# Attention scores from plain fp32 products of Q and K, two heads at a time, in a fused attention and Mamba layer

**Profiler page.** How to read it: one execution, slowest core, us unless ns; L and a number is a source line. 1 busy time by engine, 2 the same in 40 slices (tenths; PEclk the granted TensorE clock), 3 DMA queues, 4 the chain that set the end, 5 groups by cost and what they waited for, 6 DMA issues and landing times. The chain is left out here.

```text
span 1365.5 us, 22247 instructions
## 1 busy us (share of the span) xinstructions
PE 1165.6 (85%) x6797; PEld 830.6 (61%) x6797; DVE 825.0 (60%) x2332; ACT 711.8 (52%) x1972; POOL 563.5 (41%) x932
## 2 busy tenths in 40 slices
PE   7999898978989789988999799897899979997545
PEld 6666665666656656666566666566666756665223
DVE  3554679437783577645886277844777458753542
ACT  3665575626655376445756266463665447552301
POOL 2232545426252354334553263523634345533432
PEclk9999999999999999999999999999999999999566
DMA  4000000000000000000000000000000000000000
GB/s 135 1 2 1 8 1 1 1 17 1 0 1 1 18 1 1 0 9 10 1 1 1 17 1 1 1 1 17 1 0 1 1 17 1 1 0 9 0 1 8
DMA packets 12978, 10.01 MB, mean 7 GB/s; under 512 B 2218, under 2 KB 11712, under 8 KB 12864
## 3 DMA queue, kind: packets, MB, share of 16 engines
q1 hardware_dynamic: 12048, 7.47, 1.8%
q10 hardware_dynamic: 816, 1.05, 0.2%
HBM read 6.42 MB, written 2.10 MB: 6 GB/s over the span
## 5 line engine op out<-in xcount | busy, mean ns | idle before, releaser
L755 ACT ACTIVATE Pr<-Sm,nb 128x128 f32<-128x128 f32 (+3 forms) x512 | 286.6, 560 | 312.8 <-DVE nb L932 312.5
L932 DVE CUSTOM_DVE_ANT_0 Sm<-psS,mask 128x128 f32<-128x128 f32 (+3 forms) x512 | 242.0, 483 | 243.6 <-PE psS L401 241.3
L1177 POOL TENSOR_TENSOR Gl<-G,Gh 128x512 fp32r<-128x512 f32 x120 | 158.9, 1324 | 404.0 <-DVE Gh L923 265.4
L399 PE MATMUL psS<-hTh,Gh 128*128 128x128 f32 (+3 forms) x512 | 211.5, 413 | 84.2 <-issue 43.1
L475 PE MATMUL psT<-eye_row,Pr 128*128 128x128 f32 x1280 | 207.4, 277 | 10.6 <-ACT PT L764 10.6
L399 PEld LDWEIGHTS psS<-hTh,Gh 128*128 128x128 f32 x512 | 100.3, 196 | 169.5 <-issue 117.0
L505 PE MATMUL psO<-PT,V 128*64 128x512 f32 (+3 forms) x1024 | 185.6, 464 | 0.8 <-issue 0.8
L475 PEld LDWEIGHTS psT<-eye_row,Pr 128*128 128x128 f32 x1280 | 159.8, 143 | 42.0 <-ACT PT L764 17.5
L401 PE MATMUL psS<-hTh,Gl 128*128 128x128 f32 (+3 forms) x512 | 169.0, 330 | 0.0
L400 PE MATMUL psS<-hTl,Gh 128*128 128x128 f32 (+3 forms) x512 | 168.5, 329 | 0.0
L764 ACT COPY PT<-psT 128x128 f32<-128x128 f32 (+2 forms) x384 | 135.9, 358 | 0.9 <-PE psT L475 0.7
(11 more groups left out here) (184 smaller groups left out, 1954.5 us busy)
## 6 DMA issues: line engine op xcount, KB each, us to landing
xin<-in_x SPq DMA_DIRECT2D x8, 256.0 KB, 3.0
out<-x SPq DMA_DIRECT2D x8, 256.0 KB, 2.2
PT<-in_wq_t SPq DMA_DIRECT2D x1, 512.0 KB, 3.7
PT<-in_wk_t ACTq DMA_DIRECT2D x1, 512.0 KB, 5.4
PT<-in_wv SPq DMA_DIRECT2D x1, 512.0 KB, 6.7
wo<-in_wo SPq DMA_DIRECT2D x1, 512.0 KB, 7.4
w<-in_w SPq DMA_DIRECT2D x2, 256.0 KB
win_t<-in_win_t SPq DMA_DIRECT2D x1, 386.0 KB
```

What stands on the lines that cost most here:

```text
L399: nc.tensor.matmul(ps, lh, rh, start=True, stop=False)
L755: nc.scalar.activation(Pr[h % 2][:, TRI_AT[t]:TRI_AT[t] + w], Sm[n % 3][:, 0:w], ACT.Exp, bias=nb[:, n:n + 1], scale=-1.0, accum_out=den[: ...
L932: nc.vector.tensor_tensor_reduce(out=Sm[n % 3][:, 0:w], in0=psS[use_of(h, t) % 2][:, bank_at(t):bank_at(t) + w], in1=mask[:, TOK - w:TOK], ...
L1177: nc.gpsimd.tensor_tensor(Gl[h % 2][:], G[:], Gh[h % 2][:].bitcast(F32), ALU.subtract).then_inc(s["gl_ready"], 1)
```

**Starting point.**

| what | value |
| --- | --- |
| median of 3 runs | 1369.76 us (1367.1 to 1370.07) |
| the profiled execution | span 1365.5 us |
| TensorE busy | 1165.6 us, 85% |
| VectorE busy | 825.0 us, 60% |
| ScalarE busy | 711.8 us, 52% |
| GpSimd busy | 563.5 us, 41% |
| the probabilities' exponentials (ScalarE, 512) | 286.6 us |
| mask and maximum (VectorE, 512) | 242.0 us |
| score passes (TensorE, 3 x 512) | 211.5, 168.5 and 169.0 us |
| Gl (GpSimd, 120) | 158.9 us |

**Reference program.**

```python
qkv = jnp.einsum('bse,ehd->bshd', x, qkv_w) + qkv_b
q, k, v = jnp.split(qkv, 3, axis=-1)
logits = jnp.einsum('bqhd,bkhd->bhqk', q, k)
logits = logits / jnp.sqrt(jnp.asarray(q.shape[-1], logits.dtype))
logits = jnp.where(mask, logits, _large_negative_number(logits.dtype))   # causal
probs = jax.nn.softmax(logits, axis=-1)
attn = jnp.einsum('bhqk,bkhd->bqhd', probs, v)
return jnp.einsum('bqhd,hde->bqe', attn, out_w) + out_b
```

**Modification.** The setup no longer multiplies query and key weights; it splits each into a high and a low fp32r part. Per pair of heads Q and K are projected, 128 rows each (two heads of 64), in three fp32r passes like G, and ScalarE copies them out with their biases. The scores are one plain fp32 product over 64 rows per tile and head; head 0 of the pair lies in rows 0 to 63 and writes bank psS0, head 1 in rows 64 to 127 and writes psS1. Gh and Gl, the cast on VectorE and the subtraction on GpSimd are gone. The slots are now laid out by pair (8 slots) and no longer by head (4 slots); VectorE copies the widest transposed tile of each head as before, and some slots of the tail and the front move.

```diff
-                def scores(u):
-                    h, tiles = tiles_of(u)
-                    if u >= 2:
-                        before, read = tiles_of(u - 2)
-                        pe.wait_ge(s["sm_ready"], NT * before + read[-1] + 1)
-                    if tiles[0] == 0 and h >= 1:
-                        pe.wait_ge(s["gh_ready"], h)
-                        pe.wait_ge(s["gl_ready"], h)
-                    for t in tiles:
+                def scores(p, u):
+
+                    if u == 0:
+                        if p >= 1:
+                            pe.wait_ge(s["sm_ready"], 8 * p)
+                            pe.wait_ge(s["qk_evac"], 2 * p)
+                    else:
+                        pe.wait_ge(s["sm_ready"], 8 * p + 2 * UNITS[u][0])
+                    for t in UNITS[u]:
                         w = tile_cols(t)
-                        q = slice(P * t, P * t + P)
-                        last = three_passes(psS[u % 2][:, bank_at(t):bank_at(t) + w], (Gh[h % 2][:, q], Gl[h % 2][:, q]),
-                                            (hTh[:, 0:w], hTl[:, 0:w]))
+                        for hh in range(2):
+                            half = slice(HD * hh, HD * hh + HD)
+                            last = nc.tensor.matmul(psS[hh][:, bank_at(t):bank_at(t) + w], Q[p % 2][half, P * t:P * t + P],
+                                                    K[p % 2][half, 0:w], start=True, stop=True)
                     last.then_inc(s["s_full"], 1)
...
-                def project_g(h):
...
-                    three_passes(psG[:], (mh[:, h, :], ml[:, h, :]), (hTh[:], hTl[:])).then_inc(s["g_full"], 1)
+                def project_qk(p, wh, wl):
+
+                    free_g()
+                    in_g["qk"] += 1
+                    cols = slice(P * p, P * p + P)
+                    three_passes(psG[:], (wh[:, cols], wl[:, cols]), (hTh[:], hTl[:])).then_inc(s["qk_full"], 1)
...
-                    nc.scalar.activation(G[:], psG[:], ACT.Identity, bias=cq[:, h:h + 1]).then_inc(s["g_evac"], 1)
+                    nc.scalar.activation(dst[p % 2][:], psG[:], ACT.Identity, bias=bias[:, p:p + 1]).then_inc(s["qk_evac"], 1)
...
-                    nc.vector.tensor_copy(Gh[h % 2][:], G[:]).then_inc(s["gh_ready"], 1)
...
-                    nc.gpsimd.tensor_tensor(Gl[h % 2][:], G[:], Gh[h % 2][:].bitcast(F32),
-                                            ALU.subtract).then_inc(s["gl_ready"], 1)
...
-        PAIR_AT = dict(invert=6, spread=6, turn_r=11, copy_r=11, attend=(10, 11, 12, 13), normalise=14)
+        S_AT = (0, 3, 5)
+        MASK_AT = (0, 0, 1, 1, 3, 4, 6, 7)
+        EXP_AT = (0, 0, 1, 1, 4, 4, 6, 7)
+        TURN_AT = (4, 7, 10)
+        COPY_A = (5, 5, 6, 6, 8, 9)
+        COPY_D = (11, 12)
+        Q_AT, K_AT = 1, 3
+        PAIR_AT = dict(invert=9, spread=9, turn_r=11, copy_r=11, attend=(13, 13, 14, 15), normalise=16)
```

More of the change, by code:

```diff
@@ L64, in tile_cols, with unit_of @@
     return P * (t + 1)
[L68 to L78, removed]
+UNITS = ((0, 1), (2,), (3,))
+def unit_of(t):
+    return max(t - 1, 0)
+ORDER = tuple((t, hh) for t in range(NT) for hh in range(2))
 def bank_at(t):
@@ L108, in layer @@
         PT = [sb(f"PT{i}", [P, NT, TOK]) for i in range(4)]
-        wq_t = PT[0][:, 0:2, :].rearrange("p a (b e) -> p (a b) e", e=P)
-        wk_t = PT[0][:, 2:4, :].rearrange("p a (b e) -> p (a b) e", e=P)
+        wq = PT[0][:, 0:2, :].rearrange("p a c -> p (a c)")
+        wk = PT[0][:, 2:4, :].rearrange("p a c -> p (a c)")
         wv = PT[1][:, 0:2, :].rearrange("p a c -> p (a c)")
         wo = sb("wo", [P, PAIRS, P])
-        bq = sb("bq", [P, PAIRS, 2])
+        bq = sb("bq", [P, PAIRS])
+        bk = sb("bk", [P, PAIRS])
         bv = sb("bv", [P, PAIRS])
@@ L140, in layer @@
         lora2 = sb("lora2", [50, P])
-        cq = sb("cq", [P, HEADS])
-        mh = sb("mh", [P, HEADS, P], F32R)
-        ml = sb("ml", [P, HEADS, P], F32R)
+        wqh = sb("wqh", [P, HEADS * HD], F32R)
+        wql = sb("wql", [P, HEADS * HD], F32R)
+        wkh = sb("wkh", [P, HEADS * HD], F32R)
+        wkl = sb("wkl", [P, HEADS * HD], F32R)
         wvh = sb("wvh", [P, HEADS * HD], F32R)
@@ L158, in layer @@
         V = sb("V", [P, NT, HEADS * HD])
-        G = sb("G", [P, TOK])
-        Gh = [sb(f"Gh{i}", [P, TOK], F32R) for i in range(2)]
-        Gl = [sb(f"Gl{i}", [P, TOK], F32R) for i in range(2)]
+        Q = [sb(f"Q{i}", [P, TOK]) for i in range(2)]
+        K = [sb(f"K{i}", [P, TOK]) for i in range(2)]
         Sm = [sb(f"Sm{i}", [P, TOK]) for i in range(3)]
@@ L263, in layer @@
                       (dt_bias, "dt_bias"), (a_log, "a_log"), (d_col, "d_col"), (mnorm, "mnorm"), (b1, "b1"), (b2, "b2")]
-        QK_LOADED = 3 * 16
+        QK_LOADED = 4 * 16
         ATTENTION_LOADED = 16 * len(attention_loads)
         TAIL_LOADED = 16 * len(tail_loads)
[L267 to L282, removed]
+        PAIR = 2 * NT
+        SLOTS = 76
         FOLD_AT = {8: ["lora1"], 10: ["lora2"], 12: ["lora3"]}
@@ L303, in layer @@
-            front_h=68, front_split=67, front_g=69, front_gh=75, front_gl=71)
+            conv=(18, 18, 19, 19, 19, 20, 21, 21, 21, 23, 24, 25), tanh=(19, 21, 23, 25),
+            silu=(20, 22, 25, 27), ztanh=(19, 22), zsilu=(20, 24), decay=22, xdt=(28, 29), bc=(30, 31, 33),
+            scan=(35, 36, 37, 38, 41, 43, 46, 47), mul=(35, 37, 38, 39, 43, 44, 48, 49), y=(46, 51),
+            ysq=(47, 52), ss=54, rs=56, u2=56, ssum=59, r3=61, h3=62, x2b=67, h3T=63, gelu=(65, 68), x3=69,
+            rstd4=69, norm4=72, x3b=67, n4T=74, x4=72, front_stats=39, front_rstd=39, front_norm=45,
@@ L312, in layer @@
+        MASK_AT = (0, 0, 1, 1, 3, 4, 6, 7)
[5 more added lines that the diff above has]
+        PAIR_AT = dict(invert=9, spread=9, turn_r=11, copy_r=11, attend=(13, 13, 14, 15), normalise=16)
+        LAST_AT = dict(invert=9, spread=9, turn_r=11, copy_r=11, attend=(13, 13, 13, 14), normalise=14)
         PROJECT = 70
-        ACT_TILES = 3
+        ACT_COPIES = len(COPY_A)
+        DVE_COPIES = len(COPY_D)
@@ L315, in pair_slot @@
         def pair_slot(p, stage):
[L316 removed]
+            return PAIR * p + (PAIR_AT if p < PAIRS - 1 else LAST_AT)[stage]
         def pairs_at(k, stage):
@@ L323, in attend_at, with steps_at @@
             return [(p, j) for p in range(PAIRS) for j in range(NT)
-                    if NT * (2 * p + 1) + (PAIR_AT if p < PAIRS - 1 else LAST_AT)["attend"][j] == k]
+                    if PAIR * p + (PAIR_AT if p < PAIRS - 1 else LAST_AT)["attend"][j] == k]
+        def steps_at(k, table):
+            return [(p, n) for p in range(PAIRS) for n in range(len(table)) if PAIR * p + table[n] == k]
         def iteration(ia, it, nxt, block):
@@ L367, in wait_read, with copied @@
                 eng.wait_ge(free(name), count(name))
[L369 to L374, removed]
+            def copied(p, n):
+                return (s["pt_act"], ACT_COPIES * p + n + 1) if n < ACT_COPIES else (
+                    s["pt_dve"], DVE_COPIES * p + n - ACT_COPIES + 1)
             @block.sync
@@ L404, in _ @@
             def _(pe):
[L405 to L421, removed]
                 def products_out_bias():
@@ L464, in scores, with turn @@
                     last.then_inc(s["s_full"], 1)
[L466 to L477, removed]
+                def turn(p, u):
+                    n = 2 * UNITS[u][-1] + 2
+                    pe.wait_ge(s["p_ready"], 8 * p + n)
+                    if u == 0:
+                        if p >= 1:
+                            pe.wait_ge(*copied(p - 1, 7))
+                    else:
+                        pe.wait_ge(*copied(p, 2 * UNITS[u][0] - 1))
+                    for hh in range(2):
+                        for t in UNITS[u]:
+                            for j in range(t + 1):
+                                last = nc.tensor.transpose(psT[hh][:, bank_at(t) + P * j:bank_at(t) + P * j + P],
+                                                           Pr[hh][:, TRI_AT[t] + P * j:TRI_AT[t] + P * j + P], ident)
+                        last.then_inc(s["t_full"], 1)
@@ L659, in front_use @@
                         transposed(name, xn)
-                    elif name == "gx":
+                    else:
                         if setup:
-                            pe.wait_ge(su_act, 1)
-                            pe.wait_ge(su_dve, 1)
+                            pe.wait_ge(su_act, 2)
+                            pe.wait_ge(su_dve, 2)
                         pe.wait_ge(s["hTh_ready"], 1)
@@ L688, in _ @@
                     if att:
[L689 to L692, removed]
+                        for p, u in steps_at(k, S_AT):
+                            scores(p, u)
+                        for p, u in steps_at(k, TURN_AT):
+                            turn(p, u)
                         if 0 <= k - V_AT < 2 * NT:
@@ L696, in _ @@
                             turn_r(p)
-                        if t == G_AT["project"] and step + 1 < HEADS:
```

(158 more changed lines are left out.)

75 lines of the change are left out of this document (28 added, 47 removed), and 5 rows, old and new, of the table PE_AT.

**Outcome.** Run time went up by 15.0%.

The changed kernel takes 1571.2 us (median of 4 runs, 1564.69 to 1583.52) against 1369.91 us before: ratio 1.1496, 95% interval 1.1461 to 1.1531. The forecast was 1,255 us, faster; it is slower by 201 us.

The account below looks back on a forecast made before the run. TensorE was taken to bound the loop, busy 141.53 of 160 us. Savings of 14.5 x 7 = 101 us, some 10 in the first batch and 2 in setup gave 1,370 - 113 = 1,257; predicted 1,255 us, from 1,180 to 1,350.

Parts of the forecast that it names:

- The product on TensorE: Score product in the loop: plain fp32, two heads overlapping, 2.7 us a pair replaces 4.0; net gain 1.3 to 1.7.
- Nearly all of it on the path, as TensorE is the bound: In the loop, nearly all of TensorE's net 10 to 13.5 us a pass shortens the time.
- The allowance of 1 us a pass for the shared score banks: In the loop, both score banks fill together, so next scores wait for the last unit's masks: 1 us lost.
- The strongest way to the other side: Score product: row halves do not overlap, about 5.4 us a pair, time about 1,410 us; slower overall given 0.10.
- The freed chain of G: Before each head's scores, G, Gh, Gl go; gives back 2 to 4 us of TensorE's 18 us idle a pass.

**Why the prediction was wrong.**

The main cause of the measured outcome is where the new order put the copies out of PSUM and the projections, not the product that the order was made for, and not the order by pairs as such. With the product and the order by pairs as changed and nothing but seven slot numbers put elsewhere, the kernel took 1337.6 us instead of 1571.2 us.

**The product on TensorE: right.** The forecast was that two heads side by side over 64 rows each take 2.7 us a pair instead of about 4.0 or somewhat more, if row halves overlap as the column halves of the product with V do. They do: at full clock the tiles take 0.86 us (128 and 256 columns), 0.85 us (384) and 1.06 us (512), 2.77 us a pair. The passes before took 0.80, 0.61 and 0.79 us, 2.20 us a head and 4.4 us a pair. That the sum came out so near has some luck in it: it took the duration of the row it leaned on (1.08 us) and not the 1.01 us between its start and the next, and it put nothing on top for the narrow tiles; the one made up for the other. What it was worth in time is a little less than forecast. With the three passes put back into the changed order the kernel took 1660.1 us (one run), 89 us more, but 20 us of these are a longer stand when a loop pass starts. The 69 us left are 8.6 us a batch; forecast were 10 to 13.5. The Trainium skill ("TensorEngine Tiling (Array Packing)", Key Properties) says that tiles of the array work independently of each other; the traces agree, with 1.06 us for 512 columns of one head alone and 1.06 us for both.

**"Nearly all of it on the path, as TensorE is the bound": the step that failed.** It took the busy share of the kernel before (142 of 160 us) for a property of the work. It was one of the old order, in which the two banks of scores and the two of transposed tiles took turns: the transposes of a unit waited for the copies of the unit before the last one, and all waits before them came to 10.6 us. In the changed kernel each head has one bank of each kind, so every unit waits for the copies of the unit just before it. TensorE is busy 78% of the loop, against 88%, and waits in every pair.

**The allowance of 1 us a pass for the shared score banks: too small by a factor of some 37, and for the wrong resource.** With the old passes in the changed order a loop pass, from one load of the next sequence to the next, is (1353.8 - 177.2) / 6 = 196.1 us long, against 159.5 us before, so the order costs about 37 us a pass. What the allowance missed were the banks of the transposed tiles and the places of ScalarE's and VectorE's copies in the order. ScalarE copied the third transposed tile of a pair out of its bank behind the exponentials of the next pair. Those wait for masks, the masks for scores that TensorE had only just made, and TensorE could not go on to the widest tile before the copy: 1.9 us a pair, 123 us in all. With these copies alone put ahead of the exponentials the kernel took 1449.6 us. VectorE's copies of the widest tile, one slot earlier as well, made it 1392.7 us. The projections of Q and K and the transposes of R, which share one bank, set apart by slots beside that, made it 1337.6 us. The waits were to be had from the kernel's text: for every bank that is waited for, see what stands ahead of its copy in the copying engine's order, and what that waits for. The Trainium skill ("TensorEngine Tiling (Array Packing)", Performance Considerations, PSUM Bottleneck) warns that tiling speeds up TensorE but not the copies out of PSUM. Here the copies' busy time is not what binds, with ScalarE at 45%; their place is.

**The strongest way to the other side was the wrong one.** It was row halves that do not overlap, at 5.4 us a pair and 1,410 us. The price was about right: heads one after another took 2.75 us each, 5.5 us a pair, and a kernel with the new product in the old order, so without overlap, 1384.0 us, 26 us under the price. But it did not happen, and the way that did, a chain through the order of three engines, was not among the rivals.

**The freed chain of G: about the size forecast.** Forecast was that without G's copy, cast and subtraction 2 to 4 us of TensorE's idle time a pass come back. In the kernel before TensorE waited this long for the subtraction on GpSimd (total, times, longest):

```profile
PE psS L399 <- POOL Gl L1177: 34.8, 42, 2.1
```

That is 4.4 us a batch, and it is gone from every kernel with the new product. With the new product in the old order idle time was 65 us less than before, but that kernel's TensorE had 92 us more work, which fills waits by itself, so the 65 us are not the chain's alone.

**The start of a loop pass: not in the sum.** Six times TensorE stands before the first scores of a pass. First the kernel before, then the one with seven slot numbers moved:

```profile
PE psS L399 <- issue: 43.1, 6, 7.5
```

```profile
PE psS L446 <- PEq L1249: 23.8, 6, 4.3
```

The changed kernel has the second figure too. The change so won 19 us there that nobody forecast, and of the 31 us by which the kernel with the slots moved beats the one before these are well over half. Why the stand is shorter was not tested. One of the two queues that load instructions (q8) moved 1.11 MB in the kernel before and in the one with the three passes put back (44.1 us), and 0.21 MB in the changed kernel; but the new product in the old order, with as many TensorE instructions as the changed kernel, moved 0.95 MB and stood 45.5 us.

**The clock: not in the sum.** The changed kernel and the one with seven slot numbers moved execute the same 6,240 matmul instructions, yet TensorE was busy 1160.2 us in the first and 1082.5 in the second. The windows of the changed kernel around the wait of 2.31 us (columns: busy of TensorE, weight loads, VectorE, ScalarE, GpSimd, then the granted clock) show one place where that comes from:

```profile
811.50:814.10 2.60, 2.60 (x19) 1.53 (x19) 1.21 (x10) 0.57 (x5) 2.52 (x4) 1.00 0.00 0
814.10:816.50 2.40, 0.09 (x2) 0.03 (x1) 2.24 (x7) 2.40 (x10) 1.60 (x5) 0.96 0.00 0
816.50:820.40 3.90, 3.90 (x16) 2.47 (x16) 0.41 (x1) 0.44 (x1) 0.00 (x0) 0.59 0.00 0
820.40:832.00 11.60, 9.30 (x59) 4.49 (x57) 8.59 (x21) 4.34 (x13) 3.17 (x2) 1.00 0.00 0
```

TensorE stands, and right behind that the granted clock is 0.59 on the mean of 3.9 us, so mostly at 1.2 GHz, before it is back at 2.4 GHz. The scores over 384 columns, which come there, take 1.50 us and not 0.85. The Trainium skill ("TensorE: Matmul & The Clock Gate", A second HAM failure mode: psum-queue depth-cycling) describes this for a kernel that goes round through PSUM banks and stands often and briefly between groups of matmuls: the clock goes down and up, and throughput is lost by that. The traces agree: the granted clock of the loop was 0.96 before, 0.91 in the changed kernel and 0.95 with seven slot numbers moved. Estimate: busy time times granted clock, summed over windows of 10 us, is 1052 us in the changed kernel and 1029 us in the other, so some 55 of the 78 us go with the clock. No run separates it.

What stays open: whether the forecast's 1,255 us can be reached. At 1337.6 us TensorE still stands 256 us (1338.1 - 1082.5), more than the 200 us of the kernel before. Of these, 16.4 us stand before the first projection of the next sequence's Q (7 waits for VectorE, in the changed kernel too), which no run touched.

**What to carry to other kernels.**

A cheaper instruction that needs a new order of the work must be priced with the order. Before forecasting, write down for each PSUM bank (a buffer that TensorE fills and another engine empties) who fills it, who empties it, and what stands ahead of the emptying in that engine's order; if something there waits for work that the filling engine has yet to do or has only just done, the round trip is paid every time round.

The busy share of the busiest engine is a property of a schedule. When every engine's busy time falls and the span grows, look at the one group whose idle time before it rose (here from 10.6 to 192.4 us) and try moving the copy it waits for, which here was a change of two numbers.

**What the runs showed of the hardware that was not expected.**

- Plain fp32 products over 64 rows in the two row halves of the array overlap fully: 512 columns take 1.06 us for one head and 1.06 us for two. Alone, such a product (1.06 us) is dearer than three fp32r passes over 128 rows (0.79 us in the kernel before).
- A wait of 2.3 us on TensorE was followed by some 4 us at a mean granted clock of 0.59. With the same instructions and fewer such waits TensorE's busy time fell by 78 us.
- TensorE stood 3.9 to 4.3 us at the start of each of six loop passes in the changed kernel and 6.9 to 7.5 us in the kernel before. The cause is open.
